# Part of a graph network's listed sums scattered with addition into the node rows, with three chunks normalised last

### What does this kernel compute?

```python
def _edge_conv(x, src, dst, edge_attr, W, b, denom):
    msg = jnp.concatenate([x[src], edge_attr], axis=1) @ W + b
    s = jax.ops.segment_sum(msg, dst, num_segments=x.shape[0])
    return s / denom[:, None]
...
h = _edge_conv(x, src, dst, edge_attr, W0, b0, denom)
outputs = [h]
for W, b in ((W1, b1), (W2, b2), (W3, b3)):
    cat = jnp.concatenate(outputs, axis=1)
    z = _edge_conv(cat, src, dst, edge_attr, W, b, denom)
    outputs.append(z)
return outputs[-1]
...
x = _layernorm(x + _L0_gnn_ref(x, ...), axis=-1)
```

### What does the change do?

Listed nodes in the first three chunks (nodes below 4,992) lie in blocks 0 to 15. Their scaled sums are now scattered with addition into the z half of the node rows, so the last three chunks yield their results, and those blocks are neither gathered nor stored. Blocks 14 to 57 keep the wide gather and the store; blocks 14 and 15 are treated both ways, with the indices of the nodes that don't belong put out of bounds. The three chunks load their z after the additions and come after all blocks in VectorE's and ScalarE's order. A flag worked out when the list is made tells whether the list fits these limits; otherwise the old order is kept as a second branch. Some semaphores are merged to make room.

```diff
+HORDER = [b for lo, n in HBATCH for b in range(lo, lo + n)]
+HIGH_REST = [b for b in HORDER if b not in FORDER[0:FPHASES[-1]]]
+HIGH_WORK = [("rows", t) for t in range(len(HBATCH))] + [("chunk", c) for c in range(LEARLY, LCH)]
 MTILES, MCHUNKS = HALF * CUNITS[1], CUNITS[1]
 MBLOCKS = 64
 FEW_UNITS = [next(i for i, end in enumerate(units) if end >= most) for units, most in ((RUNITS, MTILES), (SUNITS, MTILES), (MUNITS, FB))]
...
-            def load_chunk(c):
+            def load_x(c):
                 b = c % RING
                 if c >= RING:
                     e.wait_ge(st_o[b], 16 * (c // RING))
                 e.dma_start(XLS[b], xv[CHUNK_AT[c]]).then_inc(ld_xz[b], 16)
+
+            def load_z(c):
+                b = c % RING
                 if c >= ZRING:
                     e.wait_ge(s["ln_stat"], c - ZRING + 1)
                 e.dma_start(ZL[:, c % ZRING, :].rearrange("p (r c) -> p r c", c=D), zv[CHUNK_AT[c]]).then_inc(ld_xz[b], 16)
 
-            for c in range(LCH):
+            for c in range(LEARLY):
                 if c == REST_AT + 3 + RING:
                     e.wait_ge(s["rest_done"], 1)
                     e.dma_start(out[N - LREST:N, :], RX[0:LREST, 0, :]).then_inc(s["rest_out"], 16)
-                load_chunk(c)
+                load_x(c)
+                load_z(c)
+            for c in range(LEARLY, LCH):
+                load_x(c)
+            e.wait_ge(s["low_added"], 1)
+            for c in range(LEARLY, LCH):
+                load_z(c)
...
+                limits = over_limits(e)
                 update_rows(1, FPHASES[1:3], FEW_UNITS[2])
                 round_(2, UNITS_S, few, end=FEW_UNITS[1])
...
                 round_(3, UNITS_R, few, range(FPHASES[4], FPHASES[5]), FEW_UNITS[0])
-                gather_wide(FPHASES[5], FB)
...
+                with e.If(limits < FAST):
+                    for b in HIGH_REST:
+                        g.indirect_dma_start(WIDE[:, b, :], None, XZ[0:N, :], bass.IndirectOffsetOnAxis(ap=node_u[:, b:b + 1], axis=0),
+                                             bounds_check=last_node, oob_is_err=False).then_inc(gat[1], 16)
+                    e.wait_ge(gat[0], final_base[0] + 16 * FPHASES[-1])
+                    e.wait_ge(gat[1], final_base[1] + 16 * len(HIGH_REST))
+                    e.sem_inc(s["pool_tick"], 1)
+                    for b in range(LOW_END):
+                        if b % MB == 0:
+                            e.wait_ge(s["low_scaled"], b // MB + 1)
+                        g.indirect_dma_start(XZ2, bass.IndirectOffsetOnAxis(ap=low_at[:, b:b + 1], axis=0), own_row(b, W1), None,
+                                             bounds_check=last_sum, oob_is_err=False, compute_op=ALU.add).then_inc(s["low_summed"], 16)
+                    for b in range(RING):
+                        e.wait_ge(st_o[b], 16 * len(range(b, LEARLY, RING)))
+                    e.wait_ge(s["rest_out"], 16)
+                    e.sem_inc(s["pool_tick"], 1)
+                    for n, b in enumerate(HORDER):
+                        if b in HSTARTS:
+                            e.wait_ge(s["y_normed"], HSTARTS[b] + 1)
+                        if n == 2:
+                            e.wait_ge(s["low_summed"], 16 * LOW_END)
+                            e.sem_inc(s["low_added"], 1)
+                        at_ = high_at[:, b - HIGH_START:b - HIGH_START + 1] if b < LOW_END else node_u[:, b:b + 1]
+                        g.indirect_dma_start(out, bass.IndirectOffsetOnAxis(ap=at_, axis=0), WIDE[:, b, D:2 * D], None,
+                                             bounds_check=last_node, oob_is_err=False).then_inc(s["z_put"], 16)
+                    for b in range(RING):
+                        e.wait_ge(st_o[b], 16 * len(range(b, LCH, RING)))
+                    e.wait_ge(s["z_put"], 16 * len(HORDER))
...
+                def norm_high(kind, t):
                     if kind == "rows":
-                        sqrt_batch(n, FBATCH[n][1])
+                        b = t % 2
+                        lo, n = HBATCH[t]
+                        e.wait_ge(s["y_shift"], t + 1)
+                        for r in range(n):
+                            own = WIDE[:, lo + r, D:2 * D]
+                            last = a.activation(own, own, ACT.Identity, bias=shift_l[:, b, r:r + 1], scale=rs_l[:, b, r:r + 1])
+                        last.then_inc(s["y_normed"], 1)
...
-                link(v.tensor_tensor(node_u[:, 0:FB].bitcast(i32), wlo[:, 0:FB], off1[:, 0:FB], ALU.add))
...
+                link(v.tensor_copy(node_u[:, 0:FB].bitcast(i32), wlo[:, 0:FB]))
...
+                link(v.tensor_scalar(cf[:, 2:3], wlo[:, HIGH_START:HIGH_START + 1], first_high, None, ALU.is_lt))
+                link(v.scalar_tensor_tensor(out=cf[:, 3:4], in0=wlo[:, LOW_END:LOW_END + 1], scalar=first_high, in1=cf[:, 2:3], op0=ALU.is_ge, op1=ALU.mult))
+                link(v.tensor_scalar(cf[:, 2:3], cf[:, 3:4], -1.0, 1.0, ALU.mult, ALU.add))
+                link(v.tensor_tensor(counts[:, 14:15], counts[:, 13:14], cf[:, 2:3], ALU.add))
+                link(v.tensor_scalar(whi[:, both], wlo[:, both], first_high, 60000.0, ALU.is_lt, ALU.mult))
+                link(v.tensor_tensor(high_at[:, :].bitcast(i32), whi[:, both], wlo[:, both], ALU.add))
+                link(v.tensor_scalar(whi[:, low], wlo[:, low], first_high, 60000.0, ALU.is_ge, ALU.mult))
+                link(v.tensor_tensor(wlo[:, low], whi[:, low], wlo[:, low], ALU.add))
+                link(v.tensor_scalar(low_at[:, :].bitcast(i32), wlo[:, low], 2.0, 1.0, ALU.mult, ALU.add))
...
+            def high_batch(t, lo, n):
+                first = HORDER.index(lo)
+                for i in range(first, first + n, 2):
+                    q = lo + i - first
+                    if i == 0:
+                        e.wait_ge(gat[0], final_base[0] + 16 * FPHASES[-1])
+                    if q in HIGH_REST and HORDER[i - 1] not in HIGH_REST:
+                        e.wait_ge(gat[1], final_base[1] + 16 * len(HIGH_REST))
+                    for b in (q, q + 1):
+                        to = WIDE[:, b, D:2 * D]
+                        if b < LOW_END:
+                            v.tensor_tensor(to, own_row(b, W1), to, ALU.add).then_inc(s["z_made"], 1)
+                        else:
+                            v.scalar_tensor_tensor(out=to, in0=own_row(b, W1), scalar=inv_l[:, b:b + 1], in1=to, op0=ALU.mult, op1=ALU.add).then_inc(s["z_made"], 1)
+                    e.wait_ge(s["z_made"], i + 2)
+                    v.tensor_tensor(WIDE[:, q:q + 2, D:2 * D], WIDE[:, q:q + 2, D:2 * D], WIDE[:, q:q + 2, 0:D], ALU.add).then_inc(s["z_added"], 1)
+                e.wait_ge(s["z_added"], (first + n) // 2)
+                batch_stats(t, lo, n, lambda b: WIDE[:, b, D:2 * D])
+
...
+                limits = over_limits(e)
+                with e.If(limits < FAST):
+                    def shift_high(kind, n):
+                        if kind == "rows":
+                            shift_batch(n, *HBATCH[n])
+                        else:
+                            norm_chunk(n)
+
+                    for b in range(0, LOW_END, MB):
+                        own = own_rows(b, MB, W1)
+                        v.tensor_tensor(own, own, inv_l[:, b:b + MB].unsqueeze(2).to_broadcast([P, MB, D]), ALU.mult).then_inc(s["low_scaled"], 1)
+                    norm_pending()
+                    for i, (kind, n) in enumerate(HIGH_WORK):
+                        if kind == "rows":
+                            high_batch(n, *HBATCH[n])
+                        else:
+                            stats_chunk(n)
+                        if i:
+                            shift_high(*HIGH_WORK[i - 1])
+                    shift_high(*HIGH_WORK[-1])
+                    e.sem_inc(s["tick"], 1)
+                pending[:], lnk.n = held, links
+                with e.If(limits > FAST - 1):
+                    def shift_last(kind, n):
+                        if kind == "rows":
+                            shift_batch(n, *FBATCH[n])
+                        else:
+                            norm_chunk(n)
```

More of the change, by code:

```diff
@@ L99 @@
 FGROUP = [0 if i < FPHASES[-1] else max(k for k in range(7) if FLATE[k] <= i) + 1 for i in range(FB)]
+LOW_END, HIGH_START = 16, 14
+HBATCH = [(40, 4), (44, 6), (50, 8), (30, 10), (20, 10), (HIGH_START, 20 - HIGH_START)]
+HSTARTS = {lo: t for t, (lo, _) in enumerate(HBATCH)}
+HORDER = [b for lo, n in HBATCH for b in range(lo, lo + n)]
+HIGH_REST = [b for b in HORDER if b not in FORDER[0:FPHASES[-1]]]
+HIGH_WORK = [("rows", t) for t in range(len(HBATCH))] + [("chunk", c) for c in range(LEARLY, LCH)]
 MTILES, MCHUNKS = HALF * CUNITS[1], CUNITS[1]
@@ L185, in gnn_kernel @@
         EC = ECS_[:, :]
+        low_at = sb("low_at", [P, LOW_END], u32)
+        high_at = sb("high_at", [P, LOW_END - HIGH_START], u32)
         WIDE = UT[:, NSEG + 2 * P - FB * 2 * D:NSEG + 2 * P].rearrange("p (b w) -> p b w", w=2 * D)
@@ L224, in gnn_kernel @@
```

(116 more changed lines are left out.)

### What did one profiled run look like?

The page is one execution under the profiler, slowest core; times in us unless marked ns, Lnnn a source line. Parts: engine busy times, 40 slices in busy tenths (PEclk is TensorE's granted clock), DMA queues, the critical chain, the costliest instruction groups (busy, mean ns, idle before and its releaser), DMA issues.

```text
span 928.2 us, 13753 instructions
## 1 busy us (share of the span) xinstructions
PE 456.6 (49%) x2922; PEld 345.8 (37%) x2946; DVE 715.4 (77%) x2583; ACT 518.0 (56%) x1371; POOL 680.2 (73%) x652
## 2 busy tenths in 40 slices
PE   3555563887877698986791530035100555600000
PEld 1455553555555465654551520025100555600000
DVE  6986899888777987668875979479776799989920
ACT  7868785676675466665561424474264744416640
POOL 6777777777774577776675778877887777777763
PEclk9556665755567799997995865557655587855555
DMA  6799996799972476864556968989699998834220
GB/s 167 223 273 289 306 307 189 212 316 315 333 228 84 150 233 206 256 208 164 180 207 206 317 224 205 305 296 363 192 256 309 345 354 284 277 106 130 83 81 29
DMA packets 216935, 213.64 MB, mean 230 GB/s; under 512 B 18770, under 2 KB 198859, under 8 KB 216815
## 3 DMA queue, kind: packets, MB, share of 16 engines
q1 hardware_dynamic: 186159, 142.20, 49.6%
q0 software_dynamic: 26336, 44.55, 17.7%
q10 hardware_dynamic: 4320, 25.56, 6.7%
HBM read 116.83 MB, written 121.34 MB: 257 GB/s over the span
## 4 chain that ended last, share of the span: by engine, by line
DVE 42%; DMA 17%; issue 12%; PE 12%; POOL 7%; ACT 7%; DVEq 2%; ACTq 0%; SPq 0%; POOLq 0%
DVE AC L1849 7%; DMA G<-x_in,srci 5%; DVE area L1847 4%; DMA area<-x_and_z_of_nodes 4%; DVE area L1218 4%; ACT area L1003 3%; POOL G L717 3%; DMA area<-src_low_rows 2%; PE hp L2221 2%; POOL out_rows L818 2%; PE segp L2116 2%; DMA out_rows<-area 2%; DMA AC<-src_low_rows 2%; DVE UT L1891 2%; PE segp L2221 2%
## 5 line engine op out<-in xcount | busy, mean ns | idle before, releaser
L717 POOL DMA_INDIRECT G<-x_in,srci x196 | 209.4, 1069 | 66.9 <-issue 55.4
L727 POOL DMA_INDIRECT x_and_z_of_nodes<-area,sum_rows x140 | 141.5, 1011 | 67.2 <-ACT area L974 38.2
L1003 ACT ACTIVATE area<-area,AC 128x128 f32<-128x128 f32 x299 | 117.5, 479 | 41.0 <-DVE AC L1857 40.9
L2364 PE MATMUL segp<-ZERO 128*128 128x390 f16 (+1 forms) x34 | 15.8, 466 | 174.7 <-DVE EC L1877 155.9
L974 ACT ACTIVATE area<-hp,zero,inv 128x512 f32<-128x512 f32 x72 | 53.8, 777 | 66.7 <-DMA x_and_z_of_nodes<-area,sum_rows 31.3
L2116 PE MATMUL segp<-SX,G 128*128 128x128 f32 x336 | 81.1, 421 | 14.7 <-DMA G<-x_in,srci 11.5
L759 POOL DMA_INDIRECT G<-part_rows,s0r x70 | 71.4, 1020 | 22.6 <-issue 18.6
L923 ACT ACTIVATE UT<-segp,UT 128x1 f32 x168 | 43.8, 261 | 67.6 <-PE segp L2116 42.5
L2116 PEld LDWEIGHTS segp<-SX,G 128*128 128x128 f32 x336 | 71.4, 315 | 17.7 <-DMA G<-x_in,srci 13.9
L818 POOL DMA_INDIRECT out_rows<-UT,idx x58 | 57.4, 989 | 22.5 <-issue 17.3
L750 POOL DMA_INDIRECT UT<-x_and_z_of_nodes,idx x58 | 60.5, 1043 | 17.7 <-issue 17.4
(11 more groups left out here) (491 smaller groups left out, 1539.6 us busy)
## 6 DMA issues: line engine op xcount, KB each, us to landing
part_rows<-area SPq DMA_DIRECT2D x36, 768.0 KB
area<-x_and_z_of_nodes SPq DMA_DIRECT2D x30, 832.0 KB, 8.6
x_and_z_of_nodes<-ZERO SPq DMA_DIRECT2D x24, 1024.0 KB
x_and_z_of_nodes<-x_in SPq DMA_DIRECT2D x24, 1024.0 KB
area<-x_in SPq DMA_DIRECT2D x23, 832.0 KB, 7.6
out_rows<-area ACTq DMA_DIRECT2D x23, 832.0 KB, 6.0
LATE<-x_in SPq DMA_DIRECT2D x7, 832.0 KB, 7.9
out_rows<-LATE ACTq DMA_DIRECT2D x7, 832.0 KB, 5.5
```

The source lines that it names most:

```text
L717: g.indirect_dma_start(G[:, slot, 0:D], None, x, bass.IndirectOffsetOnAxis(ap=srci[:, c:c + 1].bitcast(u32), axis=0), bounds_check=last_no ...
L727: g.indirect_dma_start(XZ2, bass.IndirectOffsetOnAxis(ap=sum_rows[:, c:c + 1], axis=0), HS3[:, q % 2, j, 3 * D:4 * D], None, bounds_check= ...
L1003: last = a.activation(XLS[b][:, k], XLS[b][:, k], ACT.Identity, bias=shift[:, b, r:r + 1], scale=rs[:, b, r:r + 1])
```

### How fast was the old version?

| | us |
|---|---|
| median of three runs | 928.49 (926.11 to 928.8) |
| the profiled execution | 930.01 |
| its span | 928.2 |
| VectorE busy | 715.4 (77%) |
| GpSimd busy | 680.2 (73%) |
| ScalarE busy | 518.0 (56%) |
| TensorE matmul busy | 456.6 (49%) |
| 58 wide gathers (L750) | 60.5 busy, 17.7 idle before them |
| 58 stores of blocks (L818) | 57.4 busy, 22.5 idle before them |
| issue to landing of one chunk's z, median | 8.6 |

### Did it help?

Faster: a run takes 0.65% less time than it did.

The changed kernel takes 921.41 us (median of 20 runs, 917.55 to 925.32) against 926.5 us for the kernel before (median of 20, 922.85 to 930.92). The ratio is 0.9935, 95% interval 0.9921 to 0.9949, so it is faster by 0.65%: 6.0 us by the ratio, 5.1 us between the medians. The two traced executions, 930.01 and 922.76 us, lie further apart than the medians, so the 7.2 us between them are read for where the time goes and not for its size.

What follows compares the result with a forecast made beforehand. GpSimd's queue was taken as the bound: 823 + 29.8 + 1.5 + 44 x 1.29 = 911 us against 916.4, 5.4 earlier, less 1 to 2 us allowed for list operations; predicted 924.5 us, between 919.5 and 930.5.

Steps and rivals of the forecast that it cites:

- GpSimd's queue is the bound: After round three's last row gather, GpSimd's queue was said to run almost without a gap until 916.4 of 928.2 us.
- 36.3 us of gathers and stores go: On GpSimd's queue at the end, 14 wide gathers at 1.30 us and 14 stores at 1.29 us were to go.
- The two gaps go: Gaps of 3.61 and 1.53 us in GpSimd's queue should vanish, about 4.5 us, as block order no longer follows chunk stores.
- 16 scatters with addition cost 29.8 us: New on GpSimd's queue: each scatter with addition holds it 1.56 us, 1.86 with the issue; 16 cost 29.8 us.
- Additions start at 823 us, and the third store waits 1.5 us for the sums: Additions follow VectorE's scaling, estimated at 823 us against 818 for the last gather; wait before the third store, 1.5 us.
- The list's extra VectorE operations shift everything by 1 to 2 us: About ten small VectorE operations added where the lists are made; unknown whether hidden, so 1 to 2 us allowed.
- The chunks stay off the path although they wait for the additions: Chunks, waiting for their z until about 857 us, should end with their stores near 893, before GpSimd's queue.
- the queue's end: GpSimd's last store: 823 + 29.8 + 1.5 + 44 x 1.29 = 911 us against 916.4, 5.4 us earlier.

### Why was the prediction right?

The forecast was 924.5 us, 4.0 below the three runs of before that it had; the change is faster, by 5.1 us between the medians and 6.0 by the ratio. The main cause: GpSimd issues the gathers and scatters of rows by index one after another on one queue, which runs almost without a break to the end and sets it. The change took 28 issues of 1.29 to 1.30 us (14 wide gathers, which fetch x and z of a block of 128 listed nodes, and 14 block stores) and 4.6 us of gaps off that queue, and put 16 scatters with addition of 1.93 us and one wait of 3.25 us on it. In the trace its last store ends at 909.2 us instead of 916.4.

- *GpSimd's queue is the bound.* Right. With the 14 wide gathers put back on the queue, bringing what nobody uses, the kernel took 939.8 us, 18.4 us more, where 14 x 1.30 = 18.2. With 9 us more of statistics on VectorE it took 920.77 us, no change.
- *36.3 us of gathers and stores go.* Right for the gathers by that run. For the stores, the trace has 58 in 79.53 us before and 44 in 56.99 after; the 22.5 us of difference are 14 x 1.29 = 18.1 and the gaps. No run put the stores back alone.
- *The two gaps go (1.53 and 3.61 us, in which the block stores waited for ScalarE to normalise blocks whose turn came behind a chunk).* Right: 4.5 us forecast. The kernel before, with its last three chunks and the order behind them left out, had no gap, and its stores took 4.6 us less; it ran in 921.72 us, 5.0 less. Most of the net gain is of this size: what was exchanged on the queue nearly cancels.
- *16 scatters with addition cost 29.8 us.* Somewhat low: 30.95. The price came from scatters with addition that the kernel before already held, at 1.56 us, and not from its plain stores at 0.98. Written without the addition, the same 16 took 0.98 us each, and the kernel 910.2 us. Whoever costs the new issues as plain stores forecasts some 10 us too much gain.
- *Additions start at 823 us, and the third store waits 1.5 us for the sums.* Both somewhat high: 821.3 and 0.07 us. The start moves from execution to execution: it came 4.3 us after the start of the last gather in the changed kernel's trace and 5.6 us after it in the trace with the statistics taken twice, both times 0.27 us after VectorE's first scaling operation. The 1.5 us were taken from the scatters with addition of an earlier stage (664 to 709 us), which needed 6.2 us (median) to land with the DMA engines 90% busy. At the end, with the DMA engines 34% busy, they needed 3.4 us (at most 3.8), and 4.3 us pass from the start of the last addition until the two stores ahead of the wait have left the queue.
- *The list's extra VectorE operations shift everything by 1 to 2 us.* This step failed as far as the traces show. The list's operations take 2.8 us instead of 0.7 and end at 498.8 us instead of 495.4, but the 28 gathers that GpSimd runs then, which wait for stored part rows and not for the list, run at the same times (498.19 to 534.09 us as against 498.04 to 534.24), and the first wide gather of the end starts only 0.3 us later. The operations look hidden. No run took them out, and that last start lies between 803.3 and 809.4 us over the traces of all the kernels, so one pair of traces does not settle a microsecond.
- *The chunks stay off the path although they wait for the additions.* Right: the last one's store was forecast to end near 893 us; it was issued at 889.2 and landed 4.0 us later, some 16 us before the last block store ended.

That the queue's end was forecast at 911 us and came at 909.2 is in part luck: the start and the wait were 1.7 and 1.4 us too high and the scatters 1.15 us too low. The start, the wait and the allowance for the list together made the forecast gain too small. Of the 3.1 us between 924.5 and the measured 921.41, 2.0 come from elsewhere: the three runs of before had a median of 928.49, the twenty 926.5.

The Trainium skill, "DMA: Bandwidth & Descriptors", section "SWDGE vs HWDGE vs iDMA", says that accumulating during a DMA is tied to transfers issued from GpSimd, whose descriptors are computed in software. The trace agrees as far as it goes: additions, gathers and stores stand one behind the other on GpSimd, and the addition shows as its own time there, 1.58 us against 0.98. No run here tried another queue.

### What carries over to other kernels?

Where many indirect transfers (rows gathered or scattered by index) end a kernel, count them on their queue by kind, with the price of each kind from a trace: here 0.98 us for a store, 1.00 for a gather and 1.58 for a scatter with addition, each with 0.30 of issue. An exchange of 28 cheap issues for 16 dear ones is worth less than the count suggests (36 us off, 31 on), and a fix of the order that closes gaps can be worth as much. A wait behind several semaphores is put down to the one that came last, and another may end right behind it: the first addition's wait of 3.25 us ended with VectorE's scaling, and with VectorE done 17 us ahead it was still 3.03 us and ended 1.2 us after the landing of the last gather.

### What did the runs show of the hardware?

The addition's price lies on the issuing queue, not only in the transfer: for the same 128 rows of 512 bytes, 1.58 us instead of 0.98 on GpSimd, and 3.4 us instead of 2.3 to land. The landing of such scatters differed from stage to stage, 6.2 us (median) with the DMA engines 90% busy against 3.4 with 34%, while the time on the queue was the same, 1.56 and 1.58 us. That the load is the reason is likely but not shown; no run changed it alone.
